# In odd units, TensorE's side work ahead of the sum over n and ScalarE's decays ahead of its copies

### Which function is being tuned?

```python
def step(h, inp):
    xt, dtt, Bt, Ct = inp
    dA = jnp.exp(dtt[:, :, None] * A)
    h = dA * h + (dtt * xt)[:, :, None] * Bt[:, None, :]
    y = jnp.einsum('ben,bn->be', h, Ct)
    return (h, y)
...
# before it: x @ W_in.T, causal convolution of 4 taps, silu, xc @ W_xp.T, softplus
# behind it: y * silu(z) @ W_out.T, layernorms, and the network:
h = jax.nn.silu(_tlin(x, w1_w, w1_s)) * _tlin(x, w2_w, w2_s)
h = jax.nn.gelu(_tlin(h, h1_w, h1_s), approximate=False)
h = jax.nn.gelu(_tlin(h, h2_w, h2_s), approximate=False)
return _tlin(h, w3_w, w3_s)
```

### What was edited?

In units in which TensorE has no drive to issue (the odd ones while a scan runs, and all of those behind the last scan), it issues the unit's side work ahead of the sum over n of the unit before. In odd units ScalarE issues the four decays of the unit after next ahead of the eight copies of the second part of `make_v`. No instruction is added, removed or resized.

```diff
                     to_drive, ends_pass = scans and unit + 1 in PE_UNITS, unit % NG == 0
                     if to_drive and not ends_pass:
                         drive(at, unit + 1, 0)
+                    late = not to_drive
+                    if late:
+                        side(at, unit)
                     if before_scans or scans and unit:
                         accumulate(at, unit - 1)
                     if to_drive and ends_pass:
...
-                    side(at, unit)
+                    if not late:
+                        side(at, unit)
...
                     else:
-                        if in_scan(at, unit + V_AHEAD - 1):
-                            make_v(at, unit + V_AHEAD - 1, 1)
                         if in_scan(at, unit + 2):
                             decays(at, unit + 2, 0)
                             decays(at, unit + 2, 1)
+                        if in_scan(at, unit + V_AHEAD - 1):
+                            make_v(at, unit + V_AHEAD - 1, 1)
                     side(at, unit)
```

### What does the profiler show before the change?

The page is one execution under the profiler, slowest core; times in us unless marked ns, Lnnn a source line. Parts: engine busy times, 40 slices in busy tenths (PEclk is TensorE's granted clock), DMA queues, the critical chain, the costliest instruction groups (busy, mean ns, idle before and its releaser), DMA issues.

```text
span 12940.6 us, 179717 instructions
## 1 busy us (share of the span) xinstructions
PE 10252.6 (79%) x51484; PEld 5806.4 (45%) x51484; DVE 11981.1 (93%) x7080; ACT 10854.8 (84%) x23460; POOL 11392.3 (88%) x5924
## 2 busy tenths in 40 slices
PE   5667878878787887877878788887878878788777
PEld 2334544445444444544445444444444445444445
DVE  5999999999999999999999999999999999999992
ACT  5788888888888888888888888888888988888883
POOL 4889899998999899998999999989998999989992
PEclk7778989899898998989989898898989989899898
DMA  2223333333333333333333333333333333333332
GB/s 86 80 84 113 120 108 125 122 106 112 112 125 113 113 124 99 128 111 118 118 110 121 108 124 122 105 113 113 126 113 113 125 101 130 110 120 119 109 111 98
DMA packets 610266, 1459.04 MB, mean 113 GB/s; under 512 B 68928, under 2 KB 110032, under 8 KB 604672
## 3 DMA queue, kind: packets, MB, share of 16 engines
q1 hardware_dynamic: 609152, 1446.18, 34.4%
HBM read 1355.09 MB, written 90.83 MB: 112 GB/s over the span
## 4 chain that ended last, share of the span: by engine, by line
PE 28%; ACT 25%; issue 21%; DVE 15%; POOL 10%; DMA 1%; DVEq 0%; SPq 0%; POOLq 0%; ACTq 0%
DVE state L1268 10%; PE driven L882 9%; ACT state L1078 8%; ACT v_sb L1091 8%; POOL state L1298 7%; PE y_ps L904 5%; PE q_ps L837 4%; DVE driven L1257 3%; PE q_ps L824 2%; PE p_ps L745 2%; PE b_ps L872 2%; POOL v_sb L1365 1%; ACT L1078 1%; PE p_ps L753 1%; PE p_ps L769 1%
## 5 line engine op out<-in xcount | busy, mean ns | idle before, releaser
L1298 POOL TENSOR_TENSOR state<-state,c_rep 128x1024 f32<-128x1024 f32 x4096 | 9670.2, 2385 | 1134.3 <-DVE state L1268 1131.9
L1268 DVE TENSOR_TENSOR_SCAN state<-state,driven 128x1024 f32<-128x1024 f32 x4096 | 9104.6, 2270 | 474.6 <-PE driven L882 269.0
L1078 ACT ACTIVATE state<-ud_rep,cols_sb 128x512 f32<-128x512 f32 x8192 | 5180.6, 709 | 2.5 <-DMA ud_rep<-ud_rows 0.3
L1091 ACT ACTIVATE v_sb<-u_t,b_t 128x128 f32<-128x128 f32 x12288 | 3981.5, 506 | 1157.9 <-PE driven L882 1154.4
L882 PE MATMUL driven<-consts_sb,v_sb 128*128 128x128 f32 x16384 | 2660.0, 316 | 1629.7 <-DVE state L1268 1600.7
L882 PEld LDWEIGHTS driven<-consts_sb,v_sb 128*128 128x128 f32 x16384 | 2149.6, 162 | 3294.1 <-DVE state L1268 2177.3
L904 PE MATMUL y_ps<-state,consts_sb 128*32 128x512 f32 x16384 | 2510.4, 689 | 426.2 <-POOL state L1298 423.2
L1257 DVE TENSOR_TENSOR driven<-ud_rep,b_ps 128x1024 f32<-128x1024 f32 x2048 | 2391.3, 1213 | 18.0 <-DMA ud_rep<-ud_rows 18.0
L837 PE MATMUL q_ps<-hid,wq_sb 128*128 128x256 f32 x7936 | 2026.9, 400 | 155.6 <-ACT hid L1056 94.3
L837 PEld LDWEIGHTS q_ps<-hid,wq_sb 128*128 128x128 f32 x7936 | 1461.3, 194 | 858.0 <-issue 671.8
L1365 POOL TENSOR_TENSOR v_sb<-u_t,b_t 128x512 f32<-128x512 f32 x1024 | 1158.9, 1132 | 13.0 <-ACT u_t L1004 13.0
(11 more groups left out here) (141 smaller groups left out, 5488.9 us busy)
## 6 DMA issues: line engine op xcount, KB each, us to landing
c_rep<-bc_rows SPq DMA_DIRECT2D x2048, 256.0 KB, 3.0
ud_rep<-ud_rows SPq DMA_DIRECT2D x512, 512.0 KB, 4.0
wq_sb<-in_h SPq DMA_DIRECT2D x512, 512.0 KB, 3.8
wq_sb<-in_f SPq DMA_DIRECT2D x128, 512.0 KB, 4.2
wp_sb<-in_win SPq DMA_DIRECT2D x64, 512.0 KB, 4.2
dt_sb<-conv_taps SPq DMA_DIRECT2D x32, 1024.0 KB, 5.3
ud_rows<-u_pad SPq DMA_DIRECT2D x128, 256.0 KB, 3.4
ud_rows<-dt_sb SPq DMA_DIRECT2D x128, 256.0 KB, 3.6
```

The lines of the kernel that those rows point to most:

```text
L1078: ins = act.activation(state[:, unit % STATE_RING, j, :], ud_rep[:, nth % 2, j, 1, :], ACT.Exp, scale=a_neg[:, d, c, j, g:g + 1])
L1091: ins = act.activation(v_sb[:, unit // 2 % V_RING, tt, :, :, n].rearrange("p j e -> p (j e)"), u_t[:, nth % 2, tt, :], ACT.Identity, scale ...
L1268: dve.tensor_tensor_scan(flat, flat, driven[:, q % DRIVE_RING].rearrange("p j t -> p (j t)"), 0.0, ALU.mult, ALU.add).then_inc(scanned, 1)
L1298: pool.tensor_tensor(part, part, c_rep[:, unit % ROW_RING, :].unsqueeze(1).to_broadcast([P, 2, T]), ALU.mult).then_inc(was_read, 1)
```

### What were the times without the change?

| | |
|---|---|
| time, median of three runs | 12,943.73 us (12,937.34 to 12,951.34) |
| the profiled execution's own time | 12,942.39 us |
| its span | 12,940.6 us |
| VectorE busy | 11,981.1 us (93%) |
| GpSimd busy | 11,392.3 us (88%) |
| ScalarE busy | 10,854.8 us (84%) |
| TensorE matmuls busy | 10,252.6 us (79%) |
| mean granted TensorE clock | 0.893 |

### What happened to the run time?

Change in run time: +0.24%.

The changed kernel takes 12,973.2 us (median of 13 runs, 12,959.16 to 12,991.3) against 12,938.57 us for the kernel before in 13 runs: ratio 1.0024, 95% interval 1.0016 to 1.0033. By the two medians it is 35 us slower, which is 0.27%; the ratio is an estimate over all runs, not the quotient of the medians. One execution of the kernel before, among those that the experiments are compared with, took 14,822 us at a granted clock of 0.61 and is left out of every comparison.

The account below looks back on a forecast made before the run. VectorE was taken to bound the kernel, so the change was worth what it took off VectorE's waits before scans. 12,944 - 110 (decays) + 35 (TensorE half) = 12,869, say 12,870 us, range 12,760 to 12,980.

Parts of the forecast that it names:

- Step 1: ScalarE, odd units: decays issued 2.55 us earlier end most of VectorE's 162.9 us of waits on them, about 110 us saved.
- Step 2: ScalarE, odd units: the displaced copies of v are read a scan or more later; no cost was booked.
- Step 3: TensorE: sums behind side work that waits for ScalarE delay scans 1.1 us at three places an image; 35 of 53 us lost.
- Step 4: TensorE's sums wait 423.2 us for GpSimd; side work could fill that, but little of it reaches VectorE.
- The rival: Delayed sums push drives late at some 300 places by 0.7 us, decays' gain halved: 13,075 us; slower had chance 0.20.

### Why was the prediction wrong?

The forecast was 12,870 us, faster by 0.6%; the change made the kernel 0.24% slower, 12,973.2 against 12,938.57 us. The time lies just inside the stated range, whose upper end was 12,980, but on the other side of the kernel before, to which the forecast gave a chance of 0.20. Two terms of its sum were mis-sized: the gain of ScalarE's new order was 54 us and not 110, and the cost of TensorE's was 89 us and not 35.

**The main cause.** The loss is made by the TensorE half, the side work ahead of the sum, in sixteen of the 64 odd units. There the side work waits for something else (a gelu, a silu, ScalarE's steps on dt, a weight DMA, a VectorE step): these units hold 587 of some 680 us of such waiting. The sum over n, which used to run while TensorE had to wait anyway, now stands behind the wait, and the next drives, which make the driven term for VectorE's scans, behind the sum. With side work first in these sixteen units only, and the new order on ScalarE, the kernel took 12,983 us against 12,946 before; with side work first in the other 48 only, it took 12,886. VectorE's wait on the drives next behind the sixteen was 95 us before, 151 with ScalarE's new order alone and 236 in the changed kernel; on all other drives it stayed (174, 178 and 177).

**What bounds the kernel: right.** The forecast read the change from VectorE's waits in front of its scans. VectorE's busy time is the same to 3 us (11,981 and 11,978), so what changed is its waits. But they are not only those in front of scans: the changes at its step on `b_parts` (10 to 48 us with ScalarE's new order alone, without the one long wait at the start) and at its reading of the finished sum (4 to 17 us in the changed kernel) were not in the forecast.

**Step 1, the decays come earlier: right mechanism, gain twice too large.** The forecast said that ScalarE's decays ahead of its copies of v would end most of the 163 us that VectorE waited for decays, and so save 110 us. The wait fell further than that, to 13.5 us, but with this half alone the kernel was only 54 us faster. Of 153 us taken away, 37.5 came back at VectorE's `b_parts` step, and 59.5 as waits on drives. What failed was to book a removed wait as a gain without looking at what stood right behind it: where a scan waited 3.12 us for the decays in unit 29, the step behind it then waited 3.47 us with ScalarE's half alone, for a chain that starts from a read which ScalarE does behind both decays and copies, and no earlier than before. Units 28 and 29 took 14.96 us as against 14.94. The Trainium skill, "Perfetto Trace Analysis", section "Optimization Strategy", says to find the gaps of the engine that bounds, see what blocks there, and make that come sooner. The run with this half alone agrees that this shortens the kernel, but by 54 us out of 153: here the length of the gaps was not what they were worth.

**Step 2, the displaced copies of v do no harm: right.** With the ScalarE half alone TensorE waited for late copies in the first and last image only, and the scans behind lost 0.4 us; in the changed kernel they lost nothing.

**Step 3, the TensorE half costs 35 us: right mechanism, mis-sized.** The forecast named it: where side work waits for ScalarE, the sum falls between that work and the next drives, and the scan behind waits 1.1 us more. It counted three such places in an image, behind a gelu or silu, and took 35 of 53 us. Measured on top of the new ScalarE order the half costs about 89 us (+35 with both, -54 with ScalarE's alone). The price per place was near: behind the side work that waits for the two gelus and for the first of two silus (units 55, 123 and 27) VectorE's waits on the drives are 22, 22 and 21 us longer over 16 images than with ScalarE's new order alone, 1.4 us a place. That part comes back elsewhere was right too: with side work first in ten units, these three among them, the half cost 40 us in time where the waits on drives rose by 85.

The number of places was wrong. The forecast looked for activations on ScalarE only behind a gelu or silu. ScalarE's steps on dt (74 and 48 us of TensorE's waiting), the weight DMA (68) and the `o_sb` step (43) were not looked for. When seven more units kept the sum first, besides nine of those ten, the kernel went from 12,925 to 12,886 us, so these cost as much again. Of that, 12 us are VectorE's wait for the finished sum at the end of a pass, a path that the forecast did not have.

By itself, with ScalarE's old order, the half costs 37 us: VectorE's wait on the decays fell from 163 to 120 us, as some of its scans now waited for a late drive where they had waited for the decays anyway. So the two halves are not a sum of their terms: ScalarE's new order takes away waits under which the late drives had cost nothing. Behind that first silu this is plain: over 16 images the scans wait 1.9 us for the drives with the TensorE half alone, where they wait 36 us for decays, and 21 us for the drives with both.

**Step 4, the wait on GpSimd has little worth: right.** TensorE's wait for GpSimd at the sum fell from 423 to 332 us, and side work first in the 48 units that wait little neither cost nor gained anything to be seen (12,886 us against 12,890 with ScalarE's order alone).

**The rival.** The way to the slower side was named with the right mechanism, late sums that push drives in odd units, but priced at some 300 places at 0.7 us and 13,075 us. (Its own sum doesn't follow its words: with the gain of 110 us halved it is 13,099.) Over ScalarE's new order alone VectorE's wait on drives grew by 85 us behind 16 x 16 = 256 places, 0.33 us each. With the half's whole cost of 89 us against a gain of 54, half of what was forecast, that is enough to end 35 us on the slower side.

### What carries over to other kernels?

On an engine that runs its work in order, put work that can run now ahead of work that must wait, place by place, and not by a rule over all places: the same exchange was free in 48 units (12,886 us), and with the sixteen in place of the 48 the kernel took 97 us more (12,983). Before moving a piece behind another, list from the trace every place where that other piece waits, for any engine or DMA, not only the kind of wait that came to mind. And a wait taken off the bounding engine is worth its length only if no other wait stands behind it; here a third of it was left.

### What did the runs show of the hardware?

The sum's eight products take 1.06 us at a granted clock of 1.00 and 1.94 us at 0.50, the lower level of 1.2 GHz. Behind the last gelu, where TensorE had been idle for 6.48 us, the products and then the sum ran at 0.50, and only the drive behind them at 1.00; in the kernel before the sum ran ahead of the gap there, at 1.00. So at this place the sum, moved from before a gap to after it, got dearer by 0.88 us besides coming later. The Trainium skill, "TensorE: Matmul & The Clock Gate", section "Part 1: The HAM clock gate (the "warmup" mystery)", says that "the default state is throttled, and activity releases the throttle"; the windows here agree: 0.50 behind the idle time, and 1.00 at the drive that follows the products and the sum.

TensorE did not run the sum ahead of the waiting products, though GpSimd had finished its inputs at 6419.53: the sum's first product starts at 6428.60, where the last product behind the gelu ends. The Trainium skill, "TensorE: Matmul & The Clock Gate", section "Step-by-step: what each phase is for", says that the matmuls stay in program order, and the trace agrees.
